# Loading and scaling a later stage's weights one stage earlier, in a five-stage transformer kernel

### What does this kernel compute?

```python
h = patches(x) @ W.T + b                      # 16 image tokens a sample
h = concatenate([h, txt], axis=1)             # 93 tokens a sample
h = h + attention_smoothed(layernorm(h))      # 12 heads of 16
# gated experts: all 8 routed ones and 2 shared ones on all tokens
x = layernorm(h)
routed = einsum('tei,ehi->teh', silu(x @ gate[e].T) * (x @ up[e].T), down)   # 192 -> 768 -> 192
h = h + einsum('teh,te->th', routed, top2_weights(x)) + mean_of_shared(x)
# memory mixer
x = layernorm(h)
z = silu(causal_conv(x @ W_in, conv_w))
re, im = running sums over the tokens of weighted cos and sin of z
out_n = gated_rmsnorm(match(re, im, q), x @ W_gate) * gated_norm_weight
y_val, y_gate = split(einsum('blkf,kfn->blkn', out_n, W_readout))            # 12 heads, 128 -> 384
h = h + (y_val * sigmoid(y_gate)) @ W_out
# a second block: attention and 8 experts with gelu
h = h + (block(layernorm(h)))
```

### Which lines change?

The four parts of the mixer's weights are loaded by SyncE in the first attention, behind experts 0 to 2, and no longer behind experts 4 to 7. GpSimd scales the readout's rows in the first attention, after the low parts of expert 0 and before those of expert 1, which stay in the experts' stage.

```diff
@@ program
                 eb.load_gate(sp)
                 for e in range(SLOTS):
                     eb.load(sp, e)
+                for part_ in range(4):
+                    mw.load_part(sp, part_)
 
             def first_low(po):
                 for e in range(LOW_AHEAD):
                     eb.low(po, e)
+                mw.scale(po)
 
             embed(k, a, first_loads, mw, aw)
             attention(k, "at1_", k.H, aw, spread, smooth=True, sync_work=expert_loads, pool_work=first_low, setup=mw)
-            experts(k, "ex1_", cw, NE + 2, eb, True, True, k.H, spread, sync_more=mw.load_part, pool_more=mw.scale,
-                    low_from=LOW_AHEAD)
+            experts(k, "ex1_", cw, NE + 2, eb, True, True, k.H, spread, low_from=LOW_AHEAD)
```

### What does the profiler show before the change?

How to read it: one execution, slowest core, us unless ns; L and a number is a source line. 1 busy time by engine, 2 the same in 40 slices (tenths; PEclk the granted TensorE clock), 3 DMA queues, 4 the chain that set the end, 5 groups by cost and what they waited for, 6 DMA issues and landing times. The chain is left out here.

```text
span 458.8 us, 8478 instructions; the slowest of 8 cores (456.4 to 458.8 us)
## 1 busy us (share of the span) xinstructions
PE 419.3 (91%) x3086; PEld 317.8 (69%) x3086; DVE 293.7 (64%) x681; ACT 246.1 (54%) x508; POOL 164.5 (36%) x122
## 2 busy tenths in 40 slices
PE   1839995899999999999999999999989979999995
PEld 2726784477777777777766656567967957788884
DVE  3787858665555555555677999968668456444443
ACT  2666553344444444444469966756355566566662
POOL 3001605800564545669113613250018410444530
PEclk9959999799999999999999999999999999999999
DMA  8906950007699998510030200000058001456400
GB/s 180 253 27 167 288 116 1 0 1 190 172 330 302 301 300 228 148 44 0 2 139 0 70 1 1 1 1 0 1 148 215 2 8 43 117 154 171 122 2 26
DMA packets 26254, 49.03 MB, mean 107 GB/s; under 512 B 3747, under 2 KB 18956, under 8 KB 25572
## 3 DMA queue, kind: packets, MB, share of 16 engines
q1 hardware_dynamic: 25940, 48.32, 38.5%
q10 hardware_dynamic: 272, 0.16, 0.1%
HBM read 48.13 MB, written 0.29 MB: 106 GB/s over the span
## 5 line engine op out<-in xcount | busy, mean ns | idle before, releaser
L1251 DVE TENSOR_TENSOR ex_lo<-PS,ex_hi 128x372 bf16<-128x372 f32 x108 | 58.9, 545 | 70.6 <-ACT ex_hi L1206 70.2
L872 POOL TENSOR_TENSOR ex_ul<-ex_f 128x1536 bf16<-128x1536 f32 (+1 forms) x18 | 39.2, 2178 | 135.6 <-DMA ex_fd<-ex_down_dram 117.7
L1156 PE MATMUL PS<-ex_fd,ex_hi 128*124 128x192 bf16 x324 | 80.6, 249 | 2.2 <-DVE ex_lo L1251 2.2
L1158 PE MATMUL PS<-ex_fd,ex_lo 128*124 128x192 bf16 x324 | 80.0, 247 | 0.0
L1157 PE MATMUL PS<-ex_dl,ex_hi 128*124 128x192 bf16 x324 | 78.9, 244 | 0.0
L1206 ACT ACTIVATE ex_hi<-PS 128x372 bf16<-128x372 f32 x108 | 51.9, 481 | 40.2 <-DVE PS L1237 38.7
L1135 PE MATMUL PS<-ex_xh,ex_f 128*128 128x372 bf16 x168 | 54.4, 324 | 6.4 <-issue 4.7
L1137 PE MATMUL PS<-ex_xh,ex_ul 128*128 128x372 bf16 x168 | 54.6, 325 | 0.0
L1138 PE MATMUL PS<-ex_xr,ex_f 128*128 128x372 bf16 x168 | 54.5, 325 | 0.0
L1139 PE MATMUL PS<-ex_xr,ex_rl 128*128 128x372 bf16 x168 | 54.5, 324 | 0.0
L1136 PE MATMUL PS<-ex_xl,ex_f 128*128 128x372 bf16 x168 | 54.5, 324 | 0.0
(11 more groups left out here) (313 smaller groups left out, 855.4 us busy)
## 6 DMA issues: line engine op xcount, KB each, us to landing
ex_f<-ex_up_dram SPq DMA_DIRECT2D x28, 384.0 KB, 8.2
ex_fd<-ex_down_dram SPq DMA_DIRECT2D x18, 576.0 KB, 10.2
ex_f<-ex_up_dram SPq DMA_DIRECT2D x10, 768.0 KB, 6.6
ex_f<-ex_up_dram SPq DMA_DIRECT2D x16, 192.0 KB, 5.0
mm_wr<-mm_wr_dram SPq DMA_DIRECT2D x1, 2304.0 KB, 15.6
mm_wr<-emb_dram SPq DMA_DIRECT2D x6, 352.0 KB, 11.6
mm_wi<-mm_wi_dram SPq DMA_DIRECT2D x2, 1024.0 KB, 13.4
mm_wo<-mm_wo_dram SPq DMA_DIRECT2D x1, 1728.0 KB, 15.9
```

What stands on the lines that cost most here:

```text
L872: po.tensor_tensor(self.ul[:, h, :], self.f0[:, h, :], self.high(self.f0, h, every), ALU.subtract)
L1156: pe.matmul(y, hi[:, c % NB, t], dh, start=(c == 0 and j != 1), stop=False)
L1158: ins = pe.matmul(y, lo[:, c % NB, t], dh, start=False, stop=(c == IC - 1 and j != 0))
L1251: v.tensor_tensor(lo[:, c % NB, :], up_bank(n), hi[:, c % NB, :], ALU.subtract).then_inc(lo_ready, 1)
```

### What were the times without the change?

| | before |
|---|---|
| median of 3 runs | 484.87 us (461.81 to 532.5) |
| span of the profiled execution, slowest core | 458.8 us (all cores 456.4 to 458.8) |
| TensorE busy in it | 419.3 us, 91% |
| VectorE, ScalarE, GpSimd busy | 293.7, 246.1, 164.5 us |
| read from HBM | 48.13 MB |

### What was predicted before the run?

The prediction took TensorE to bound the experts' stage and the all-engine join, waiting for GpSimd, to end the attention. It summed 461.8 (lowest run before) + 14.3 (join) + 0.5 (clock) = 476.6 us, range 470 to 488.

### What happened to the run time?

The kernel now needs 3.9% more time.

| | before | changed |
|---|---|---|
| median | 484.87 us (5 runs, lowest 461.16) | 479.73 us (5 runs, lowest 478.82) |
| ratio of comparable runs | | 1.0389, 95% interval 1.036 to 1.0418 |
| span of the profiled execution | 458.8 us (cores 456.4 to 458.8) | 478.3 us (cores 470.0 to 478.3) |
| TensorE busy | 419.3 us | 421.4 us |

The change makes the kernel slower by 3.9%, some 18 us on 461.5. The two medians do not show it, because three of the five runs before (484.87, 492.0 and 532.5 us) and one of the changed kernel (522.1 us) were slow runs such as any kernel has now and then; the ratio and the lowest runs do.

What follows compares the result with a forecast made beforehand.

Steps and rivals of the forecast that it cites:

- nothing is gained in the experts' stage: Experts' stage: TensorE bounds it at any queue rate, so the 7.6 MB of mixer weights leaving it give nothing back.
- the stage's end waits for GpSimd: First attention's end: all engines join, so GpSimd work not done before 71 us holds up the next stage.
- the strongest way to no loss: First attention: no wait for GpSimd, or weights landing by 57 us hide the scaling; 462 us; chance of within 2%: 0.08.
- The price of the scaling: GpSimd in the first attention: the 24 scaling operations take 13.75 us, all behind the attention.
- the 14.3 us for the join: First attention's end: the join moves from 71.2 us to about 85.5 us, with every other engine idle.
- When the weights land: First attention: queues busy with experts' weights to 64 us, then 2304 KB at 309 GB/s; readout's weights land at about 71.6 us.
- a landing at 76 us: First attention's end: readout's weights landing late; landings at 67 or 76 us give 472 and 481 us.
- landing after the attention's end: First attention's end: readout's weights land at about 71.6 us, just as the attention ends; 0.4 us of the sum.
- The base of the sum: Whole kernel: the added terms start from the lowest run before, 461.8 us.
- The cold clock: Start of the next stage: TensorE's matmuls run at a lower granted clock after long idling; 0.5 us.

### Why was the prediction right in its mechanism and wrong in its size?

The main cause, shown: the engines join at the end of each stage, the scaling was put on GpSimd in a stage that ends just when the readout's weights land, and so the join waited for their landing and then for all 24 operations. With the loads moved into the attention and the scaling left in the experts' stage the kernel took 462.18 us, against 462.03 before: no loss. With a wait of GpSimd for the landing added in the attention, and no scaling there, it was 1.0% slower (4.7 us). With 12 of the 24 operations in the attention and the other 12 left out it was 2.0% slower (4.7 us more), and with those twelve, the longer ones (0.77 us each against 0.43), it is the change's 3.9% (8.6 us more). The three parts sum to the whole 18.0 us because each is the difference to the next; what confirms them is the trace, where the join comes 5.2 us after the first scaling operation with twelve of them, and 8.8 us later with all.

**That nothing is gained in the experts' stage: right.** The prediction said that TensorE bounds that stage by its own work, however full the queues are. After the change it runs 165 matmuls in a 20 us stretch without transfers, as it did before, and from its first expert matmul to the mixer's start both kernels take 146.4 us on some cores and 148.1 us on others. (The two rates that the prediction called the same, 86 matmuls in 10 us and 165 in 20, differ by 4%; TensorE was busy for the whole of both stretches.)

**That the stage's end waits for GpSimd: right.** The prediction read it from GpSimd's stand of 17.9 us before the next stage, in the kernel before. In the changed one every core starts its next stage 14.0 to 14.1 us after the first scaling operation, with ScalarE idle for 19.8 us on the slowest. The opposite case, in which the scaling hides under the attention because the weights land early, was named as the strongest way to no loss. It needs another order of the loads: with the readout's weights queued first the scaling ran from 49.4 to 63.1 us, and the loss was 0.5% (464.22 us).

**The price of the scaling, 13.75 us: right.** It was taken from the start of the first to the end of the last operation where it stood before, and measures 76.73 to 90.42, 13.7 us. (A landing at 71.6 us and 13.75 us of scaling end at 85.35 us; the prediction's 85.5, and with it the 14.3 us for the join, are 0.15 us high.)

**When the weights land, and on which core: the term that was mis-sized.** The prediction put the landing at 71.6 us: one core's queues fall idle at 64 us, then come 2304 KB at 309 GB/s. That core is one of eight, and the metric is the slowest. The start of the scaling was at 69.9 to 76.7 us by the core, 72.6 us in the mean. The mean was missed by 1 us, the core that counts by 5 us. In the kernel before, the spread could be seen: the queues' share from 64 to 72 us was 0.03 on the core that was read, and 0.57 on core 3 and 0.41 on core 5:

```profile
64.00:72.00 8.00, 7.63 (x74) 6.84 (x73) 3.51 (x14) 3.98 (x11) 0.00 (x0) 1.00 0.03 9
...
64.00:72.00 8.00, 7.62 (x74) 6.88 (x73) 3.69 (x13) 3.73 (x11) 0.00 (x0) 1.00 0.57 108
...
64.00:72.00 8.00, 7.62 (x69) 6.54 (x68) 3.99 (x15) 3.98 (x9) 0.00 (x0) 1.00 0.41 76
```

(Windows of cores 2, 3 and 5 of the kernel before; the last two figures are the DMA share and GB/s.) The prediction's own working, done for core 3, gives an estimate close to what came: its queues are busy for 0.57 of the 8 us after 64 us, so they fall idle at 68.6 us, and the landing 7.6 us later is at 76.2 us. The prediction did price a landing at 76 us, with 481 us, but as the far end of a spread around 71.6 us; the chip gave 479.73.

Of the 5.1 us that were missed on the slowest core, some 4 are the experts' weights, whose bytes were through at about 68 us there and not at 64, and 1 is the readout's own transfer, 8.7 us in place of 7.6. In that the rate was too low and the bytes were too few, and the two errors nearly cancelled: the queues moved 386 and 397 GB/s, but by 76.7 us they had moved 9.9 MB, where the experts' and the readout's weights are 8.9 (an estimate, summed from windows of 1 us). So parts that were queued behind the readout took 1 MB of the bytes ahead of its end.

The late queues did no harm in the kernel before, because nothing in the attention waited for those transfers. The change put a wait on them, and the spread between the cores grew: the spans of the eight cores lie 1.8 to 6.6 us apart in 19 executions of the kernel before, 4.2 in the mean, and 7.2 to 8.3 in four of the changed one. So the term "landing after the attention's end" was 0.4 us in the sum and 4.7 us on the chip (4.7 us too by the kernel with the wait alone), and the loss 18 us where 14.8 were forecast.

**The base of the sum: a second step that failed.** The 14.8 us were added to the lowest run before, 461.8 us, which gave 476.6 us, and the chances spoke for slower by over 2%. Against the stated median of 484.87 us the same 476.6 us is a gain of 8 us, the opposite of what the chances say, and the prediction does not settle which of the two it means. The base itself held: the kernel before took 462.03 us in the median of 19 later runs. A figure and its base belong together: against 461.8 us the forecast change was 3.2%, and the measured one is 3.9%.

**The cold clock, 0.5 us: not there.** The prediction added 0.5 us for matmuls at a lower granted clock after the hole, a term for which it showed no row. In the hole the granted clock fell from 1.00 to 0.50, the lower of its two levels (1.2 GHz), and the first eight filler matmuls of the next stage took 1.86 us in place of 1.03. But from the stage's start to the first expert matmul it is 8.95 us in both kernels: VectorE sets most of that stretch, not TensorE. In the kernel before VectorE is busy for 3.97 of 4 us in it, and TensorE for 0.21 (length, busy PE, PEld, DVE, ACT, POOL; PEclk, DMA share, GB/s):

```profile
76.00:80.00 4.00, 0.21 (x2) 0.12 (x2) 3.97 (x2) 0.19 (x1) 4.00 (x3) 0.88 0.00 0
```

### What carries over to other kernels?

Work on an idle engine is free only as long as it is done before its stage's join, and what counts is the last byte that it waits for on the slowest core, plus its own time. Before moving such work, look on every core for when the data land and when the other engines end; if a wait is put on transfers that had none, their spread between the cores becomes part of the time. And say which measured time a forecast is added to: the same 476.6 us is a loss against one and a gain against the other. Order the loads by who waits first: the same work in the same stage cost 3.9% behind three experts' weights and 0.5% ahead of them.

### What did the runs show of the hardware?

A transfer that no program waits for does not hold up the stage's end, but its issue can. With all the loads in the attention and the scaling left behind, the next stage began 0.3 us after VectorE's last operation while the queues moved 420 GB/s. With the readout's weights queued first, SyncE was the last engine at work on three cores, and the join came 0.4 us behind its last issue. The time to issue the two loads of the input weights differed by a factor of six, in the changed kernel (core 5) and in the one with the readout's weights first (core 3):

```profile
63.52 0.90 SPq L1326 DMA_DIRECT2D mm_wi<-mm_wi_dram  x2
...
67.35 5.36 SPq L1326 DMA_DIRECT2D mm_wi<-mm_wi_dram  x2
```

The DMA share was 1.06 in the one stretch (60 to 64 us) and 1.05 in the other (67 to 73 us), so busy queues alone do not make an issue slow; what does was not tried.

GpSimd's scaling did not slow the attention's VectorE operations, which read PSUM. The subtraction on the line 608 took 540 to 543 ns in the kernel before and in the one with the readout's weights first (core 3 of each), beside GpSimd's splits, beside its scaling, or beside nothing. A subtraction with both inputs in SBUF fared otherwise beside GpSimd's splits of weights (min/median/max in ns; first the line 608 in the kernel before and in the one with the readout's weights first, then the line 985 and its first instruction in the kernel before, core 2):

```profile
L608 DVE TENSOR_TENSOR at_P<-PS,at_mx x24: 541/542/543, 48.2 to 358.8; 93x372 f32<-93x372 f32 x24
...
L608 DVE TENSOR_TENSOR at_P<-PS,at_mx x24: 540/541/543, 48.2 to 361.5; 93x372 f32<-93x372 f32 x24
...
74.40 2.77 DVE L985 TENSOR_TENSOR ex_xl<-x,ex_xh 128x372 bf16<-128x372 f32 x1 [0.45 <-ACT ex_xh L954]
...
L985 DVE TENSOR_TENSOR ex_xl<-x,ex_xh x2: 547/1656/2765, 74.4 to 372.4; 128x372 bf16<-128x372 f32 x2
```

It took 547 ns in the second experts' stage, where GpSimd was idle as it began, and 2765 ns in the first, where it began 0.4 us behind a GpSimd operation of 2.75 us and ended 0.4 us behind that operation's end. The Trainium skill's page "SBUF — State Buffer", section "SBUF: two separate sides", says that a VectorE operation contends with GpSimd only in a two-port mode, or with two inputs in SBUF against a GpSimd operation that reads SBUF, and that the one which starts second then waits for the other's whole instruction; the traces agree, with 540 to 543 ns for the operation that has an input in PSUM and 2765 ns for the one with both in SBUF.

The rate of the queues changed by almost a factor of two at nearly the same share of busy time. From 64 to 68 us of the changed kernel they moved 204 and 218 GB/s on the two cores that began to scale last (cores 5 and 7), and 393 to 427 GB/s on the six others, with a share of 0.95 to 1.14 on all. From 68 to 72 us it was 359 to 427 GB/s on every core. The prediction's 309 GB/s came from another stage and fits neither. The two slow cores were still moving the experts' weights up to about 68 us, and the others had come to the mixer's (by the bytes moved, summed from windows). Whether the other cores' traffic or the form of the transfers sets the low rate was not tried.
